# A three-layer feature-cross network on one core: rounds start with layer 1, other groups are computed whole, and one relu is split in two

## What was changed

The order of a round is changed from (0, 0, 1, 1, 1, 2, ...) to (1, 1, 1, 0, 0, 2, ...): three groups of layer 1 come before the two of layer 0. The rest of the pattern is the same, and round 0 and round 1 keep their order. The whole groups were 1, 4, 7 in layers 1 and 2; they are now 1, 6, 7 in layer 1 and 1, 2, 7 in layer 2. The groups whose remainder VectorE forms were (2, 0), (2, 3), (2, 6) and are now (1, 5), (2, 0), (2, 5). By places of a round, the split groups go to GpSimd (G) or VectorE (V), and "-" is a whole group:

```diff
--- before.py
+++ after.py
@@ -37,13 +37,14 @@
 Z_SLOTS, ZH_SLOTS, X_SLOTS = 9, 5, 4
 KEEP01_SLOTS, KEEP2_SLOTS = 3, 2
 
-WHOLE_AT = (1, 4, 7)
-PATTERN = (0, 0, 1, 1, 1, 2, 1, 2, 1, 2, 1, 2, 1, 2, 1, 2, 2, 2)
-FIRST_PATTERNS = {0: (1, 1, 1, 1, 0, 0, 1, 1, 1, 1), 1: (1, 1, 1, 0, 0, 2, 1, 2, 1, 2, 1, 2, 1, 2, 1, 2, 2, 2)}
-LAST_ORDER = (1, 4, 0, 2, 3, 5, 6, 7)
-LAST_BY_DVE = (2, 5)
-BY_DVE = {(2, 0), (2, 3), (2, 6)}
+WHOLE_AT = {1: (1, 6, 7), 2: (1, 2, 7)}
+PATTERN = (1, 1, 1, 0, 0, 2, 1, 2, 1, 2, 1, 2, 1, 2, 1, 2, 2, 2)
+FIRST_PATTERNS = {-1: (0, 0), 0: (1, 1, 1, 1, 0, 0, 1, 1, 1, 1)}
+LAST_ORDER = (1, 2, 0, 3, 4, 5, 6, 7)
+LAST_BY_DVE = (3, 5)
+BY_DVE = {(1, 5), (2, 0), (2, 5)}
 LOWER_BEHIND = 2
+PASS_BEHIND, KEEP_BEHIND = 1, 3
 REST_BEHIND = {"round": 0, "subtract": 1, "multiply": 2}
 RELU_AT = {1: (1, 0), 2: (2, 3)}
 SUM01_AT, SUM2_AT = (1, 9), (2, 11)
@@ -54,7 +55,7 @@
 
 
 def is_split(layer, g):
-    return layer > 0 and g not in WHOLE_AT
+    return layer > 0 and g not in WHOLE_AT[layer]
 
 
 def pattern_of(r):
@@ -92,10 +93,11 @@
     return t if 0 <= t < TILES and place == place_of_last(0, r) + REST_BEHIND[step] else None
 
 
-def relu0_due(r, place):
+def relu0_due(r, place, behind):
 
     t = r + 1
-    return t if 0 <= t < TILES and place == place_of_last(1, r) + 1 else None
+    last = place_of_last(1, r) if r >= 0 else place_of_last(0, r) + REST_BEHIND["multiply"]
+    return t if 0 <= t < TILES and place == last + behind else None
 
 
 def tile_due(at, r, place):
@@ -122,7 +124,7 @@
 
 
 def z_in_psum(layer, t, g):
-    return (layer, g) in BY_DVE and (layer, t) != (2, TILES - 1)
+    return (layer, g) in BY_DVE and (layer, t) not in ((1, 0), (2, TILES - 1))
 
 
 def subtracted_by_dve(layer, t, g):
@@ -376,22 +378,32 @@
                 act.activation(zrest[:, :], xy[:, t % 2, 1, :], ACT.Copy).then_inc(s_rest_hi, 1)
 
             def relu(layer, t):
-                if layer == 0:
-                    act.wait_ge(s_y0, t + 1)
-                else:
-                    act.wait_ge(s_done, END[layer, t])
+                act.wait_ge(s_done, END[layer, t])
                 if layer == 2:
                     if t >= KEEP2_SLOTS:
                         act.wait_ge(s_sum2, t - KEEP2_SLOTS + 1)
                     act.activation(keep2[:, t % KEEP2_SLOTS, :], y[2][:, :], ACT.Relu,
                                    bias=bias[:, 2:3]).then_inc(s_keep[2], 1)
                     return
-                kept, passed = (slice(0, HALF), slice(HALF, P)) if layer == 0 else (slice(HALF, P), slice(0, HALF))
+                pass_on(layer, t)
+                keep_half(layer, t)
+
+            def pass_on(layer, t):
+
+                passed = slice(HALF, P) if layer == 0 else slice(0, HALF)
+                if layer == 0:
+                    act.wait_ge(s_y0, t + 1)
                 if t:
                     act.wait_ge(s_z, POS[layer + 1, t - 1, last_group(layer + 1, t - 1)] + 1)
                 for half in (slice(0, HALF), slice(HALF, P)):
                     act.activation(h[layer + 1][half, :], y[layer][passed, :], ACT.Relu,
                                    bias=bias[passed, layer:layer + 1]).then_inc(s_h[layer + 1], 1)
+
+            def keep_half(layer, t):
+
+                kept = slice(0, HALF) if layer == 0 else slice(HALF, P)
+                if layer == 0:
+                    act.wait_ge(s_y0, t + 1)
                 if t >= KEEP01_SLOTS:
                     act.wait_ge(s_sum01, t - KEEP01_SLOTS + 1)
                 act.activation(keep01[kept, t % KEEP01_SLOTS, :], y[layer][kept, :], ACT.Relu,
@@ -420,8 +432,10 @@
                     round_z(*item)
                 if (t := rest_due("round", r, place)) is not None:
                     round_rest(t)
-                if (t := relu0_due(r, place)) is not None:
-                    relu(0, t)
+                if (t := relu0_due(r, place, PASS_BEHIND)) is not None:
+                    pass_on(0, t)
+                if (t := relu0_due(r, place, KEEP_BEHIND)) is not None:
+                    keep_half(0, t)
                 for layer in (1, 2):
                     if (t := tile_due(RELU_AT[layer], r, place)) is not None:
                         relu(layer, t)
```

## What the kernel has to compute

```python
e = jnp.stack([tbl_0[ids[:, 0]], ...], axis=1)          # (512, 32, 16): 32 fields, gathered
# W0: (128, 32*32), W1 and W2: (128, 32*64)
x0 = h = e
for i in range(3):
    z = (x0[:, :, None, :] * h[:, None, :, :]).reshape(B, F * G, E)
    y = relu(einsum('oc,bce->boe', W[i], z) + b[i][None, :, None])
    if i != 2:
        x_keep, h = (y[:, :64, :], y[:, 64:, :])
    else:
        x_keep, h = (y, y)
    xs.append(x_keep)
z = sum(concatenate(xs, axis=1), axis=2)                # (512, 256)
h = concatenate([z, dense_ctx], axis=1)
h = maximum(h @ W_top1 + b_top1, 0)
h = maximum(h @ W_top2 + b_top2, 0)
y = h @ W_top3
```

## Baseline

| what | value |
|---|---|
| time, median of 3 runs | 532.83 us (531.16 to 538.27) |
| the profiled execution: time, span | 538.49 us, 536.7 us |
| TensorE (PE) busy | 486.4 us (91%), 1664 matmuls |
| VectorE (DVE) busy | 438.4 us (82%) |
| GpSimd (POOL) busy | 401.9 us (75%) |
| ScalarE (ACT) busy | 259.4 us (48%) |
| mean granted TensorE clock | 0.981 |
| first matmul starts | 31.21 us |

### One profiled run, no edit

How to read it: one execution, slowest core, us unless ns; L and a number is a source line. 1 busy time by engine, 2 the same in 40 slices (tenths; PEclk the granted TensorE clock), 3 DMA queues, 4 the chain that set the end, 5 groups by cost and what they waited for, 6 DMA issues and landing times.

```text
span 536.7 us, 5134 instructions
## 1 busy us (share of the span) xinstructions
PE 486.4 (91%) x1664; PEld 306.3 (57%) x1664; DVE 438.4 (82%) x409; ACT 259.4 (48%) x319; POOL 401.9 (75%) x241
## 2 busy tenths in 40 slices
PE   0039799999999999999999999999999999999996
PEld 0015356666566667566666667566666666566563
DVE  0348698989999897989898897989898897987970
ACT  1122636464564546445556436555555546555432
POOL 5775449898989797897989697888989573738450
PEclk9998999999999899999999899999999899999999
DMA  7599966676649585757666655857668553440000
GB/s 277 145 334 337 293 201 236 160 272 162 233 145 263 203 244 178 216 229 203 246 159 239 190 185 186 234 200 224 226 153 294 155 179 148 156 158 0 1 1 0
DMA packets 33965, 102.86 MB, mean 192 GB/s; under 512 B 6257, under 2 KB 18801, under 8 KB 23570
## 3 DMA queue, kind: packets, MB, share of 16 engines
q1 hardware_dynamic: 29842, 101.47, 58.4%
q0 software_dynamic: 4096, 1.06, 1.7%
HBM read 97.26 MB, written 5.24 MB: 191 GB/s over the span
## 4 chain that ended last, share of the span: by engine, by line
PE 65%; POOL 3%; DVE 2%; ACT 2%; issue 2%; DVEq 0%; ACTq 0%
PE y L536 29%; PE y L548 10%; PE y L529 10%; PE y L530 10%; POOL zl L347 2%; DVE z L452 2%; PE top L578 1%; PE top L564 1%; PE top L563 1%; ACT zh L370 1%; PE top L571 1%; POOL xg L340 1%; PE y L554 0%; PE top L583 0%; ACT h L393 0%
## 5 line engine op out<-in xcount | busy, mean ns | idle before, releaser
L347 POOL TENSOR_TENSOR zl<-z,zh 128x1024 fp32r<-128x1024 f32 x108 | 259.2, 2403 | 89.6 <-ACT zh L370 88.4
L536 PE MATMUL y<-z,w_whole 128*128 128x512 f32 x512 | 246.4, 610 | 33.1 <-DVE z L452 32.3
L452 DVE TENSOR_TENSOR z<-xb,h 128x1024 f32<-128x1024 f32 x211 | 249.2, 1214 | 6.5 <-ACT h L393 5.0
L370 ACT ACTIVATE zh<-z 128x1024 fp32r<-128x1024 f32 x115 | 121.7, 1058 | 137.3 <-DVE z L452 128.5
L536 PEld LDWEIGHTS y<-z,w_whole 128*128 128x128 f32 x512 | 99.8, 197 | 116.5 <-issue 104.7
L340 POOL DMA_INDIRECT xg<-in_table,idx x128 | 142.1, 1110 | 26.5 <-issue 24.5
L529 PE MATMUL y<-zh,w_hi 128*128 128x512 f32 x320 | 135.7, 424 | 9.1 <-ACT zh L370 6.1
L548 PE MATMUL y<-zl,w_hi 128*128 128x512 f32 x320 | 130.1, 496 | 2.7 <-POOL zl L347 2.7
L530 PE MATMUL y<-zh,w_lo 128*128 128x512 f32 x320 | 127.6, 399 | 0.0
L548 PEld LDWEIGHTS y<-zl,w_hi 128*128 128x128 f32 x320 | 60.5, 190 | 49.0 <-issue 37.3
L466 DVE TENSOR_TENSOR zl<-z_psum,zh 128x1024 fp32r<-128x1024 f32 x45 | 55.1, 1224 | 36.0 <-ACT zh L370 35.8
(11 more groups left out here) (29 smaller groups left out, 116.7 us busy)
## 6 DMA issues: line engine op xcount, KB each, us to landing
xb<-xx SPq DMA_DIRECT2D x64, 1024.0 KB, 5.2
xs<-xx SPq DMA_DIRECT2D x64, 256.0 KB, 6.4
xy<-xx SPq DMA_DIRECT2D x16, 512.0 KB, 4.4
xx<-xg SPq DMA_DIRECT2D x32, 128.0 KB
xg<-in_table,idx POOLq DMA_INDIRECT x128, 5.0
z<-in_w_split SPq DMA_DIRECT2D x1, 1280.0 KB, 7.4
wt<-in_wt SPq DMA_DIRECT2D x2, 512.0 KB
xx<-xg SPq DMA_DIRECT2D x32, 32.0 KB
```

Of the source, the lines that this page charges most:

```text
L347: pool.tensor_tensor(zl_of(layer, t, g), z_of(layer, t, g), zh_of(layer, t, g).bitcast(F32), ALU.subtract).then_inc(s_zl_pool, 1)
L370: act.activation(zh_of(layer, t, g), z_of(layer, t, g), ACT.Copy).then_inc(s_zh, 1)
L452: dve.tensor_tensor(z_of(layer, t, g), many, one.unsqueeze(1).broadcast_to([P, GC, N]), ALU.mult).then_inc(s_z, 1)
L536: step = pe.matmul(acc, w_whole[:, n, j, :], zs[:, j, :], start=opens and j == 0, stop=ends and j == GC - 1)
```

## Forecast, written ahead of the run

The prediction took TensorE to bound the steady rounds, so only its idle time could move: 532.8 - 1.5 - 1.0 = 530.3 us. It forecast 530.5 us, range 526 to 536.

## On the chip

Run time went up by 2.1%.

The changed kernel takes 545.94 us (median of 4 runs, 542.05 to 548.66) where the kernel before took 532.87 us. The ratio is 1.0211, with a 95% interval of 1.013 to 1.0291: the kernel got slower, and whether by more than 2% stays open. The profiled execution took 545.81 us, its span is 544.0 us.

A forecast was written before the change was run, and what follows sets the result against it.

The forecast's parts named there:

- The step that failed: Steady rounds: TensorE, busy 100.00 of 100 us, bounds; instructions unchanged, so time moves only by TensorE's idle time.
- The opposing case that the prediction named: Layer 1 opening right after layer 2: h1 and y1 late, about 13 us added, 546 us; slower by over 2%: 0.05.
- VectorE's idle before its subtractions: Round's end: VectorE idles 1.83 us while ScalarE writes the kept half; mostly removed, worth nothing in the sum.
- The small terms: Two gains reaching TensorE: 1.5 us at the start and 1 us from its waits for GpSimd.
- TensorE's 2.7 us of waits for GpSimd: Four TensorE waits for GpSimd's remainders; spacing GpSimd's groups more evenly may return 1 us.
- The 1.5 us expected at the start: Layer 1, tile 1 waits 3.0 us for tile 0's kept half; closing tile 0 earlier gives 1.5 us back.

## Afterwards

### Why the prediction was wrong

**The main cause.** In the steady rounds the changed kernel is bound by VectorE, because its layer-0 operations wait for GpSimd inside their own spans. They are the only large VectorE operations of a round with both inputs in SBUF. In the old order they stood where GpSimd mostly gathers; in the new one they stand beside GpSimd's subtractions of groups 0 and 2 of layer 1. The mean of a 128x1024 product rose from 1293 to 2031 ns and that of the 128x512 product from 680 to 2181 ns: 47.6 us more over the kernel. With one input moved to PSUM and nothing else altered, the products took 1215 and 680 ns, the large ones beside the same subtractions, and the time was 0.9956 (0.9906 to 1.0005) of the kernel before, where the changed kernel had 1.0211 (1.013 to 1.0291). With GpSimd filling zeros in place of those two subtractions the ratio was 0.9965.

The Trainium skill, page "SBUF — State Buffer", section "Who interferes with whom", states this: "A DVE instruction with two SBUF inputs contends with a GpSimd instruction that reads SBUF", and not with one that only writes it. Section "Summary: rules for kernel authors" of the same page of the Trainium skill adds that the second of the two to issue blocks until the first finishes. The traces agree: in the changed kernel a pair of products that began during a subtraction took 3.90 us and ended 2.2 us after it, near the 2.35 us that two free products take; and beside a GpSimd fill, which only writes, a product took 0.68 us where it took 2.87 us behind a subtraction.

**Why 47.6 us became 13 us.** In ten rounds of the kernel before (94.60 to 389.55 us, from one 128x512 product to that of ten tiles later) VectorE was busy for 267.1 of 294.95 us: 26.7 us of a round of 29.5, with 2.8 us idle. In the same ten rounds of the changed kernel (100.88 to 403.55 us) it was busy for 302.05 of 302.67 us, 30.2 us a round. The 3.5 us more are those of layer 0: in typical rounds the pair took 3.90 in place of 2.64 us and the 128x512 product 2.87 in place of 0.68 us. The idle time took up nearly 2.8 us of it, and a round became 0.8 us longer, 7.7 us in ten. That VectorE sets the pace is seen in the single rounds too. Before, they lasted from 28.7 to 30.8 us, the longer ones where the dense products of the head fell in or TensorE's granted clock fell to 0.91; in the changed kernel each of the ten lasts from 30.2 to 30.5 us, whatever falls in it. With only the order of a round set back in the changed kernel VectorE's operations grew by 26 us, and the ratio was 0.9961.

The ten rounds account for the whole distance of the two traces, 7.3 us (spans of 536.7 and 544.0 us). The medians are 13.1 us apart. The profiled execution of the kernel before, 538.49 us, lay 5.6 us above its median, at a mean clock of 0.981; where the rest of the 13.1 us stands is in no trace, and stays open.

**The step that failed.** The prediction held that TensorE bounds the rounds and that an unchanged list of instructions leaves its work unchanged, so that only TensorE's idle time could move, and its sum had no term for VectorE. TensorE's busy time indeed stayed (486.4 and 487.3 us), but an instruction's length depends on what runs beside it, and VectorE had only 2.8 us a round of room. The prediction saw VectorE at 89.56 of 100 us and never priced a lengthening; the runs showed VectorE's layer-0 operations 47.6 us longer, and VectorE, busy for 99.82 of 100 us, as the bound in TensorE's place. The trace of before had the sign: of layer 0's 128x1024 products the longest took 1581 ns and the median 1218.

**The opposing case that the prediction named** was that h1 and y1 come late, as layer 1 opens right after layer 2; it was priced at about 546 us. The kernel took 545.94 us, but that is chance, for those waits are not in it: TensorE waits for the kept half once, for 3.5 us at the start, as before. They do occur when the order alone is changed in the kernel before: TensorE then waited 13.2 us in seven places for the kept half, and the ratio was 1.0512. But there too the rounds of 31.7 us are the sum of VectorE's work, 29.8 us, and its idle, 1.84 us.

**VectorE's idle before its subtractions.** VectorE idled before it subtracted, while ScalarE wrote the kept half and only then rounded. The prediction had the kept half's new place remove most of this idle, and held it to be worth nothing. It went, from 36.3 to 1.7 us, but by another cause: with the kept half alone put back in the changed kernel it stayed away (1.5 us), so the new whole groups and VectorE's new groups removed it. And it is worth nothing only while VectorE has room. In the kernel with the order alone changed, the 1.84 us of it in each round are part of the ratio of 1.0512, where the changed kernel has 1.0211.

**The small terms.** TensorE's 2.7 us of waits for GpSimd went, where 1 us was forecast, but its waits for roundings grew by 3.3 us. The 1.5 us expected at the start did not come: the wait for the kept half went from 3.0 to 3.5 us. All that is small beside 13 us.

### What to carry to other kernels

When work is reordered, ask for each VectorE operation which of its inputs lie in SBUF, and what GpSimd will be doing beside it in the new place: an operation with both inputs in SBUF goes where GpSimd reads nothing, or takes one input from PSUM. Compare the mean and maximum of each group's length with that of a like shape; an operation that is sometimes longer than its twin may be waiting inside its span, and here no list of waits showed it. And weigh the second-busiest engine's idle time per round: here 2.8 us of 29.5 was all that stood between a free rearrangement and a loss.

### What the hardware showed that was not expected

- The wait is counted as busy time of VectorE (438.4 to 485.4 us). GpSimd's subtractions keep their length: a median of 2394 ns before and 2393 ns after, 259.2 and 260.6 us in all, though VectorE's layer-0 operations went from 51.1 to 98.7 us.
- GpSimd's gathers are not spared. Beside layer-0 products with both inputs in SBUF a gather is recorded at 1.76 us, before and after; with one input moved to PSUM it is 0.96 us, all gathers together take 127.0 in place of 141.1 us, and the next subtraction begins 0.99 us after the gather did, where it was 1.78 us. Spans on GpSimd are rough, but the starts say the same.
- A 128x512 product of 0.68 us took 2.85 to 2.88 us in each of the eleven steady rounds from 100.88 to 403.55 us, always behind a GpSimd subtraction that had begun about 0.2 us before it. Starting second, it waited for nearly the whole subtraction.
